# Loads of expert slots issued pair by pair, four units ahead of TensorE

**Trace summary.** The page is one execution under the profiler, slowest core; times in us unless marked ns, Lnnn a source line. Parts: engine busy times, 40 slices in busy tenths (PEclk is TensorE's granted clock), DMA queues, the critical chain, the costliest instruction groups (busy, mean ns, idle before and its releaser), DMA issues. The chain is left out here.

```text
span 1193.8 us, 35904 instructions
## 1 busy us (share of the span) xinstructions
PE 1036.7 (87%) x14842; PEld 498.9 (42%) x14842; DVE 878.6 (74%) x2392; ACT 724.3 (61%) x947; POOL 318.5 (27%) x466
## 2 busy tenths in 40 slices
PE   4557688887999999999999999999999999986493
PEld 2336233332444543544444444444454353462272
DVE  5426456777999999999999999999999990064153
ACT  4434354333776777767767777777777779615261
POOL 2730766122111210311210212211121121135545
PEclk9879799997999999999999999999999999998697
DMA  9464376235230320330230141031032000064342
GB/s 341 147 210 145 99 231 208 94 139 145 64 151 5 89 60 5 84 80 24 68 79 8 41 105 43 24 97 34 5 100 72 17 14 13 7 196 145 112 168 74
DMA packets 88783, 111.78 MB, mean 94 GB/s; under 512 B 30895, under 2 KB 72901, under 8 KB 88334
## 3 DMA queue, kind: packets, MB, share of 16 engines
q1 hardware_dynamic: 80256, 91.26, 25.7%
q0 software_dynamic: 6144, 16.28, 4.0%
q10 hardware_dynamic: 2220, 1.96, 0.6%
HBM read 58.56 MB, written 47.33 MB: 89 GB/s over the span
## 5 line engine op out<-in xcount | busy, mean ns | idle before, releaser
L1124 ACT ACTIVATE at_e<-at_s 128x1024 f32<-128x1024 f32 (+3 forms) x640 | 538.1, 895 | 207.5 <-PE at_s L1278 207.3
L603 DVE TENSOR_REDUCE pm<-at_b 128x1 f32<-128x512 f32 x714 | 469.0, 686 | 28.7 <-PE at_b L592 26.6
L592 PE MATMUL at_b<-k,q 96*32 96x512 bf16 (+3 forms) x4704 | 382.9, 353 | 14.4 <-DVE pm L604 5.0
L1278 PE MATMUL at_s<-q,k 99*32 99x512 bf16 (+3 forms) x5120 | 352.0, 348 | 4.9 <-ACT at_e L1124 3.4
L1251 PE MATMUL at_o<-at_e,v 128*32 128x512 f32 (+3 forms) x2560 | 299.5, 530 | 0.0
L1099 POOL TENSOR_SCALAR_AFFINE_SELECT at_e<-at_e 128x256 f32<-128x256 f32 x256 | 103.0, 408 | 596.7 <-ACT at_e L1124 593.7
L592 PEld LDWEIGHTS at_b<-k,q 96*32 96x32 bf16 x4704 | 131.4, 95 | 255.8 <-DVE pm L603 116.8
L604 DVE CUSTOM_DVE_ANT_0 at_junk<-at_b,maskneg 128x128 bf16<-128x128 f32 (+1 forms) x462 | 220.6, 485 | 17.3 <-issue 13.0
L1278 PEld LDWEIGHTS at_s<-q,k 99*32 99x32 bf16 x5120 | 138.2, 97 | 121.8 <-ACT at_e L1124 39.2
L1251 PEld LDWEIGHTS at_o<-at_e,v 128*32 128x32 f32 x2560 | 81.4, 110 | 43.4 <-ACT osb L1115 4.4
L412 POOL DMA_INDIRECT slots<-X,slot x64 | 62.9, 982 | 46.0 <-DVE slot L369 18.6
(11 more groups left out here) (122 smaller groups left out, 794.9 us busy)
## 6 DMA issues: line engine op xcount, KB each, us to landing
slots<-empty SPq DMA_DIRECT2D x16, 520.0 KB, 7.7
f_xe<-slots SPq DMA_DIRECT2D x14, 520.0 KB, 8.6
q_parts<-pr_parts SPq DMA_DIRECT2D x8, 768.0 KB, 3.7
q<-q_parts SPq DMA_DIRECT2D x32, 192.0 KB, 3.2
k_parts<-pr_parts SPq DMA_DIRECT2D x8, 768.0 KB, 3.9
k<-k_parts SPq DMA_DIRECT2D x32, 192.0 KB, 3.3
f_we<-w_t SPq DMA_DIRECT2D x2, 2048.0 KB, 10.4
slot_rows<-f_ye SPq DMA_DIRECT2D x16, 256.0 KB, 2.1
```

Of the source, the lines that this page charges most:

```text
L592: last = pe.matmul(bank[q:q + cols, 0:width], m.Q[s][0:ROWS, w, h, t % BT * P + q:t % BT * P + q + cols], m.K[s][0:ROWS, c, h, 0:width], s ...
L603: return nc.vector.tensor_reduce(out, bank[:, 0:width], AX.X, ALU.max)
L1124: nc.scalar.activation(ex[n % ERING][:, 2 * half:2 * half + 2, off:WIN], score[half][:, :, off:WIN], ACT.Exp).then_inc(exp_done, 1)
L1278: last = pe.matmul(score[half][k:k + COLS, h, off:WIN], K[s][:, kb // BT, hh, key:key + COLS], Q[s][:, w, hh, off:WIN], start=True, stop=True)
```

**Timings so far.**

| what | value |
|---|---|
| time, median of 3 runs | 1195.44 us (1192.76 to 1196.43) |
| the profiled execution's own time | 1196.05 us |
| span of its profile | 1193.8 us |
| TensorE matmul busy | 1036.7 us (87%) |
| VectorE, ScalarE, GpSimd busy | 878.6, 724.3, 318.5 us |
| loads of slots, 520 KB: issue to landing, median | 8.6 us |
| stores of `slot_rows`, 256 KB: issue to landing, median | 2.1 us |
| scatters into the output: issue to landing, median | 2.4 us |

**Computes.**

```python
def ffn(x, wg, W, b):                 # T = 4096, E = 8, C = T // E = 512
    probs = softmax(x @ wg)
    idx = argmax(probs)
    mask = one_hot(idx, E)
    locations = cumsum(mask, axis=0) - mask
    mask = mask * (locations < C)
    gate = sum(probs * mask)
    ...
    exp_out = einsum('ech,efh->ecf', exp_in, W) + b[:, None, :]
    return einsum('tec,ecf->tf', combine, exp_out)

x = x + 0.5 * ffn(layernorm(x), wg, W, b)
x = x + attention(layernorm(x), Wq, Wkv, Wo)   # 16 heads, causal
x = x + 0.5 * ffn(layernorm(x), wg, W, b)
```

**Change tried.** The loads are no longer issued in one loop ahead of the stores. A load whose first unit is `u0` is issued in the turn `u0 - 4` of the loop over units, and from unit 4 on it first waits until TensorE has transposed unit `u0 - 4`. In layer 0 the loop still waits in each turn for that unit's results and stores them, so that a load there also stands behind the stores of the turns before it. In layer 1 the loop has only the loads. Sizes, buffers and semaphores of the loads are as they were.

```diff
+LEAD = 4
...
-            for n, (u0, k) in enumerate(LOADS):
+
+            def load(n):
+                u0, k = LOADS[n]
+                if u0 >= LEAD:
+                    sp.wait_ge(xetp_ready, u0 - LEAD + 1)
                 sp.dma_start(xe[:, u0:u0 + k, :, :].rearrange("p u t d -> p (u t) d"),
                              xs[u0 * per:(u0 + k) * per, :].rearrange("(t p) d -> p t d", p=P)).then_inc(xe_in[n], 16)
-            if layer == 0:
-                for u in range(HALVES):
+
+            todo = list(range(len(LOADS)))
+            for u in range(HALVES):
+                while todo and LOADS[todo[0]][0] <= u + LEAD:
+                    load(todo.pop(0))
+                if layer == 0:
                     sp.wait_ge(ye_ready, (u + 1) * HALF)
                     sp.dma_start(m.Y[u * per:(u + 1) * per, :].rearrange("(t p) d -> p t d", p=P),
                                  ye[:, u % YRING, :, :]).then_inc(added[u % YRING], 16)
+            if layer == 0:
                 for n in range(YRING):
                     sp.wait_ge(added[n], HALVES // YRING * 16)
```

**Forecast.** It took layer 0's experts as bound by TensorE (about 2.17 us a unit) and layer 1 by GpSimd's 32 output scatters (1.32 us apart). Sum: 1195.4 - 4.2 + 1.9 = 1193.1 us, range 1189.5 to 1197.0.

**Effect.** The kernel needs nearly the same time, 0.23% more.

The changed kernel took 1196.96 us (median of 22 runs) against 1194.47 us for the kernel before (22 runs): ratio 1.0023, 95% interval 1.0014 to 1.0031. It is 2.5 us slower. The profiled execution after has a span of 1194.3 us; single executions of one kernel differ by several us (1189.88 to 1196.43 for the kernel before), so the two spans by themselves don't show the difference, and the stretches have to be compared.

The account below looks back on a forecast made before the run.

Parts of the forecast that it names:

- Layer 0 loses 1.9 us: Layer 0's experts: loads standing behind stores come late, 2.4 us, minus 0.5 for an early wait that goes; net plus 1.9.
- three delays of 0.8 us: Layer 0: weights of units 6, 10 and 14 land 0.8 us late each, behind results of units 1, 5 and 9; 2.4 us.
- the 0.5 us that I took off for an early wait of ScalarE: Layer 0: ScalarE's 0.96 us wait for units 2 and 3 goes, half of it felt by TensorE; minus 0.5 us.
- Layer 1 gains 4.2 us: Layer 1's end: without the load burst, GpSimd's first output scatter and its chain of 32 start 3.3 to 4.8 us sooner.
- The strongest way to slower: Both layers: the 5.2 us before layer 1's first scatter stay, layer 0's loads come 1.2 us late three times; 1198.7 us.
- the one with loads in time: Layer 0: the alternative case in which its loads land in time; about 1190.5 us.

**Why the prediction was wrong.**

I predicted 1193.1 us (1189.5 to 1197.0), no change beyond 0.3% most likely. 1196.96 lies at the upper edge of that range and the change is within 0.3%, but the direction was wrong: 2.3 us faster forecast (from 1195.4), 2.5 us slower measured (from 1194.5). The main cause of the outcome is layer 0: each load from unit 6 on (a unit is half an expert, 16 in all) is issued only after the results of the unit five before it, arrives too late, and holds up ScalarE and through it TensorE. With the pacing in layer 0 alone the kernel took 1197.44 us against 1194.0; with both layers paced but each load issued two turns of the loop earlier it took 1192.89, and ScalarE's waits for loads, 10.3 us in that stretch, were gone.

**Layer 0 loses 1.9 us: right mechanism, too small.** From the transposing of unit 5 to that of unit 15 the kernel before took 21.7 us (87.59 to 109.25), the changed one 24.9 (87.52 to 112.44): 3.3 us more. The three other traces with loads in time have 21.7 us as well, and that with the loads paced in layer 0 alone has 25.3. I had three delays of 0.8 us, for units 6, 10 and 14. Over the steps of two units that hold these loads TensorE lost 1.1, 0.9 and 0.6 us, 2.6 together; the two that I had left out, for units 8 and 12, cost 0.2 and 0.5. The landing was under-sized: for a load of 520 KB I had 3.4 us, estimated from one of 260 KB, and it took 3.9 to 4.2 us from issue to ScalarE's start (85.50 to 89.51 for the first). And the 0.5 us that I took off for an early wait of ScalarE did not show, though that wait went away: unit 5 was transposed 14.85 us after the first load, 14.83 before. The 14 matmuls ahead of the first unit, which the change doesn't touch, happened to take 5.27 us instead of 4.89 (4.49 to 5.96 in the other four traces).

**Layer 1 gains 4.2 us, because the burst of loads holds back the first output scatter: wrong.** This is the step that failed. In layer 1 GpSimd scatters the results into the output 32 times, one after the other, and this chain ends the kernel. The burst filled the DMA engines exactly until the scatter began, and I took the coincidence for the cause. The first scatter comes 5.2 us after its release (the results that it waits for) with the burst, and still 4.1 us after it without, with idle DMA engines from 1144 to 1145. With the burst left as it was and 64 idle instructions put ahead on GpSimd, it came after 0.8 us and the kernel took 1188.86 us, 5.1 us under before. So most of the wait is not the loads' doing. What fits all these traces is that GpSimd's queue had run out of instructions and waited for the next ones, and that the loads merely lengthened that. In all five traces without the padding the queue stands still at the same place, behind GpSimd's 836th instruction, until 1.8 to 1.9 us after a packet of an instruction queue has started; with the padding the 836th instruction comes at 1120.8 and its packet at 1121.9, far ahead of the scatter. That the wait depends on the instructions ahead of the scatter, and that the loads add only 1.1 to 1.6 us to it, is shown (4.1 and 4.2 us after the release with paced loads, 5.2 and 5.8 in a burst). That the packet carries what the queue lacked is inferred from the count and the times, and why the queue did not stand still at earlier packets is open.

The Trainium skill has this fetch in "Runtime: NRT & Kernel Launch", section "Instruction fetch mechanics": each engine's sequencer fetches its next block of instructions over a DMA queue of its own, and the cost of crossing a border is "mostly hidden". The traces agree in that packets of instructions come over DMA queues while the engines run, and that GpSimd did not stand still at four of its five borders from the 196th to the 708th instruction. They don't show a queue for each engine: only two carry such packets, one of them 47 packets of 8 KB, seven of which GpSimd's count accounts for. At the 836th the crossing was not hidden and cost 3.3 us (4.1 against 0.8) with paced loads and 4.4 us (5.2 against 0.8) under the burst.

**The sum.** The pacing of layer 1's loads shortened the first scatter's wait by about 1.1 us; by itself it made no difference that could be measured (1193.59 us, ratio 0.9994, 0.9984 to 1.0003). Layer 0 lost 3.3 us between units 5 and 15, and as much from the first load to attention's first gather (49.0 us against 45.7; the other three traces with loads in time have 46.0 to 46.6). 3.3 - 1.1 = 2.2 us, against 2.5 measured; with one trace of each kernel it can't be closer than some tenths.

**The strongest way to slower was there.** I had named that the wait before the first scatter stays and layer 0's loads come 1.2 us late three times, 1198.7 us. Most of that happened: 4.1 of the 5.2 us stayed, and the loads cost 3.3 us. (By its own terms that sum is 1198.5, 1195.4 + 3.6 - 0.5, and the one with loads in time 1190.7 and not 1190.5; neither changes the account.) Nothing in the trace but the coincidence had spoken for the burst.

**What to carry to other kernels.**

A load that is put into the loop of another transfer's waits inherits those waits: count from the result that lets it go, over issue, landing and the engines behind it, and compare with the lead that is left. Here four units of lead, at 2.17 us a unit, had shrunk to 3.3 us, from unit 1's results (85.1) to the last moment at which unit 6's rows were in time (88.4), and the load took 4.45 us from those results (85.06 to 89.51). Two things that end together are not yet cause and effect: look for a start of the same instruction elsewhere in the trace (after 47 us of idling GpSimd began its gather behind layer 0 only 0.8 us after its release, 117.6 to 118.4) and ask what is different, before a gain is booked on it. And an engine that begins late after a long idle time, with its wait long over, may lack instructions: put some idle instructions ahead and see whether the start moves.

**What was not expected of the hardware.**

An instruction's start on GpSimd was 3.3 to 5.0 us later than its release allowed (4.1 to 5.8 us against 0.8), until 64 instructions that do nothing useful were put ahead of it; that alone made the kernel 5.1 us faster, more than the whole change was thought to bring. And GpSimd issues its scatters at the same pace while loads fill the DMA engines: in the padded kernel the first three began 1.28 us apart at 360 GB/s, the same as in quiet stretches, though the first took 4.0 us to land, where the median of the 32 is 2.4.
